# A branch hint at the top of the item loops of a four-layer attention and feed-forward kernel

## The diff under test

The helper's loop is opened on the program object for the one engine that calls `steps`, and its back edge is hinted. [...] The body, the number of turns and the items written out are the same. Loops that other functions open themselves are left as they were.

```diff
             turns = (n - 6) // 4
-            with eng.Fori(0, turns) as t:
+            with nc.Fori(0, turns, engines=[eng.engine], hint_back_edge=True) as t:
                 for k in range(2, 6):
                     body((2 * t + k // 2, k % 2), lambda k: True)
```

## The program it belongs to

```python
x = x + _L0_xattn_ref(_layernorm(x), ctx, ctx, distances, ...)   # 16 heads, log-distance bias, softmax
x = x + _L0_ffn_ref(_layernorm(x), weight)                       # Hadamard, 4-bit rows, ternary weight
x = x + _L1_xattn_ref(_layernorm(x), ctx, ctx, mask, ...)        # masked attention
x = x + _L1_ffn_ref(_layernorm(x), w1, conv_w, conv_b, w2)       # ternary linear, conv1d, silu, linear
x = x + _L2_xattn_ref(_layernorm(x), ctx, ...)                   # causal attention
x = x + _L2_ffn_ref(_layernorm(x), W1, b1, W2, b2)               # 8 experts by position
x = x + _L3_xattn_ref(_layernorm(x), ctx, ctx, mask, ...)        # masked attention
x = x + _L3_ffn_ref(_layernorm(x), ...)                          # self-attention, then top-2 of 8 experts
```

## Baseline

| | |
|---|---|
| median of three runs | 3304.86 us (3302.09 to 3309.88) |
| span of the profiled execution | 3300.3 us |
| TensorE matmul busy | 2709.1 us (82%), 46829 instructions |
| VectorE busy | 2158.1 us (65%), 6318 instructions |
| ScalarE busy | 1557.8 us (47%), 3530 instructions |
| GpSimd busy | 738.4 us (22%), 999 instructions |
| chain that ended last | PE 61%, DVE 18%, issue 10%, POOL 4%, ACT 3% |

### One profiled run, no edit

The page is one execution under the profiler, slowest core; times in us unless marked ns, Lnnn a source line. Parts: engine busy times, 40 slices in busy tenths (PEclk is TensorE's granted clock), DMA queues, the critical chain, the costliest instruction groups (busy, mean ns, idle before and its releaser), DMA issues.

```text
span 3300.3 us, 123504 instructions
## 1 busy us (share of the span) xinstructions
PE 2709.1 (82%) x46829; PEld 1872.5 (57%) x46829; DVE 2158.1 (65%) x6318; ACT 1557.8 (47%) x3530; POOL 738.4 (22%) x999
## 2 busy tenths in 40 slices
PE   2999985899988997999989599992899993229994
PEld 1777764677663444777744466661566662217773
DVE  5777769677766776777742577777677775702223
ACT  3555554455553334565553255557455553303331
POOL 1333310333320000000001232330000002755552
PEclk9999986899999998999989799996899995559997
DMA  7333341222240000000000111113100002112215
GB/s 213 86 84 84 82 126 50 55 52 52 49 140 1 0 0 12 11 10 10 11 2 0 20 20 20 21 21 92 36 21 21 22 20 73 49 44 74 63 42 165
DMA packets 247825, 161.41 MB, mean 49 GB/s; under 512 B 135893, under 2 KB 221819, under 8 KB 246663
## 3 DMA queue, kind: packets, MB, share of 16 engines
q1 hardware_dynamic: 238470, 145.67, 17.1%
q0 software_dynamic: 9216, 13.88, 1.3%
HBM read 107.89 MB, written 56.82 MB: 50 GB/s over the span
## 4 chain that ended last, share of the span: by engine, by line
PE 61%; DVE 18%; issue 10%; POOL 4%; ACT 3%; SPq 2%; DMA 1%; ACTq 1%; DVEq 0%; POOLq 0%
PE ps L586 10%; PE ps L523 7%; DVE negmax L1307 6%; PE ps L532 6%; PE ps L731 5%; PE ps L863 4%; PE ps L853 4%; POOL slots L1839 4%; PE ps L606 3%; PE ps L572 3%; PE ps L505 3%; DVE qk L1341 2%; PE ps L601 2%; DVE rec L1339 2%; PE ps L562 2%
## 5 line engine op out<-in xcount | busy, mean ns | idle before, releaser
L1307 DVE TENSOR_REDUCE negmax<-ps 128x4 f32<-128x480 f32 (+1 forms) x1280 | 790.8, 659 | 247.0 <-PE ps L532 230.4
L941 ACT ACTIVATE ex<-ps 120x1024 f32<-120x1024 f32 (+1 forms) x640 | 660.0, 1033 | 176.1 <-PE ps L572 176.0
L1790 POOL TENSOR_SCALAR ffb<-ffb 128x480 bf16<-128x480 int32 (+1 forms) x128 | 232.4, 1816 | 617.1 <-PE ps L572 489.2
L562 PE MATMUL ps<-qk 32*120 32x128 f32 (+1 forms) x10240 | 358.3, 278 | 0.0
L926 ACT COPY mT<-ps 128x128 bf16<-128x128 bf16 x320 | 85.2, 266 | 575.6 <-PE ps L538 575.6
L586 PE MATMUL ps<-ex,vpad 120*32 120x128 f32 (+1 forms) x10240 | 348.9, 277 | 2.3 <-issue 1.4
L562 PEld LDWEIGHTS ps<-qk 32*120 32x120 f32 (+1 forms) x10240 | 312.6, 183 | 0.0
L586 PEld LDWEIGHTS ps<-ex,vpad 120*32 120x32 f32 (+1 forms) x10240 | 261.4, 110 | 56.1 <-issue 53.2
L1839 POOL DMA_INDIRECT slots<-xw,slot_of x128 | 132.2, 1033 | 582.7 <-DVEq L1685 541.3
L1288 DVE SCALAR_TENSOR_TENSOR qk<-ps,cols,cpack 128x480 f32<-128x480 f32 (+1 forms) x320 | 228.8, 715 | 40.7 <-ACT qk L920 40.6
L532 PE MATMUL ps<-qk 32*128 32x480 bf16 (+1 forms) x1280 | 251.7, 388 | 2.3 <-DVE qk L1288 1.7
(11 more groups left out here) (242 smaller groups left out, 5044.9 us busy)
## 6 DMA issues: line engine op xcount, KB each, us to landing
ffb<-b_dram SPq DMA_DIRECT2D x256, 90.0 KB, 2.2
ctxT<-in_ctxT SPq DMA_DIRECT2D x256, 60.0 KB, 1.8
ffb<-in_mask SPq DMA_DIRECT2D x256, 60.0 KB, 1.9
slots<-xw SPq DMA_DIRECT2D x1, 10560.0 KB, 31.1
h_all<-slots SPq DMA_DIRECT2D x40, 264.0 KB, 2.8
z<-xw SPq DMA_DIRECT2D x1, 8192.0 KB, 24.5
b_dram<-bparts SPq DMA_DIRECT2D x64, 90.0 KB, 1.8
w_sb<-in_L_W SPq DMA_DIRECT2D x2, 2048.0 KB, 10.7
```

Source lines behind the costliest of these rows:

```text
L562: pe.matmul(bank(g)[:, k * P:(k + 1) * P], kblk[of, j, k * nk:(k + 1) * nk], qs[of, j, :], start=False, stop=False, skip_group_check=True)
L941: act.activation(ex[0:nk, j, c * 1024:(c + 1) * 1024], b_ps[c][0:nk, :], ACT.Exp).then_inc(S["e_ready"], 1)
L1307: dve.tensor_reduce(negmax[:, j, HG * g:HG * g + HG], a_ps[g % 2][:, 0:HG * nk].rearrange("p (a n) -> p a n", a=HG), AX.X, ALU.max, negate ...
L1790: pool.tensor_scalar(mask4[:, j, :, :].rearrange("p c n -> p (c n)"), raw[:, j, :, :].rearrange("p c n -> p (c n)"), 0.0, MASKED, ALU.is_e ...
```

## A guess before measuring

It took TensorE, almost without gaps, to bound the attentions, with VectorE late in the second. Hints of 0.08 to 0.15 us over 78 turns make 6 to 12 us, partly hidden, so 7 us: 3312 us, range 3293 to 3324.

## On the chip

Run time stayed within half a per cent, up by 0.44%.

The changed kernel took 3319.89 us (median; 3314.62 to 3325.20) against 3304.86 us (3302.09 to 3309.88) before: a ratio of 1.0044 with a 95% interval of 1.0031 to 1.0057, so 15 us slower. The profiled execution has a span of 3315.5 us against 3300.3 us.

A forecast was written before the change was run, and what follows sets the result against it.

The forecast's parts named there:

- Slower, because there is nothing to fetch in a turn: All hinted loops: bodies stay resident, so the hint only adds sequencer instructions per turn; slower by over 0.2%, chance 0.44.
- The way to a faster kernel that the prediction weighed: Top of each turn, where TensorE or VectorE has a gap of 0.23 us; faster by over 0.2%, chance 0.22.
- The price per turn: Top of each of 78 turns: the hint's added instructions cost 0.08 to 0.15 us, together 6 to 12 us.
- the 0.23 us gap: Loop turn in the attentions: TensorE's extra time, VectorE's issue; whole gap with branch and register arithmetic, 0.23 us.
- The predicted 7 us: Whole kernel: the net loss taken from 6 to 12 us over 78 turns, part hiding where other engines have slack.

## Review

### Why the prediction was right, and where its sum was wrong

The main cause of the 15 us is the hint in VectorE's loops. With the hint on VectorE alone the kernel took 3316.93 us against 3302.72 us, nearly the whole loss; with the hint on TensorE alone it took 3310.13 us, most of that by a lower clock; with the hint on ScalarE, GpSimd and SyncE alone it took 3301.76 us, no loss.

- **Slower, because there is nothing to fetch in a turn: right.** The prediction read from the 89 packets of the busiest instruction queue and from turn gaps well under a load's 1.8 us that the loop bodies stay resident. After the change it is still 89 packets, and a turn is no shorter in any attention or in the convolution loop: 24.91 us became 24.97 us in the first attention. The way to a faster kernel that the prediction weighed does not show here: VectorE's gap at the top of a turn grew from 0.23 to 0.28 us. Its longest there in the kernel before, of those put down to issue, is 0.36 us, a fifth of a load's 1.8 us. That the gap is a refill after the branch was the author's estimate: no run shows it, and none shows a wait for code that the hint took away.
- **The price per turn: too high.** The prediction took 0.08 to 0.15 us for each of 78 turns, a third to two thirds of the 0.23 us gap. Measured are about 0.04 us, which is little more than the 31 to 39 ns that the trace records for a hint. And it is VectorE's hint that lengthens an attention's turn: with VectorE hinted in some attentions only, those turns grew by 0.02 to 0.06 us and the others by none, while with TensorE hinted alone no attention turn grew. The turns of the attentions come to about 3 us, and all turns to about 4 us and not to 6 to 12.
- **The missing term: what is behind the loop.** The prediction looked for waits for code only in the turns, and concluded that there was little for the hint to change. VectorE now stops for 1.40 us behind the first attention's loop, for 1.84 us behind the Hadamard loop and for 2.58 us at the entry to the expert stage, 5.8 us that the kernel before hasn't. These stops were there in all three kernels that hinted VectorE in these loops (1.28 to 1.43, 1.68 to 1.84 and 2.58 to 2.59 us), and in none of the five others, one of which had a plain instruction in the hint's place on every engine. A packet of code that came early in the loop without VectorE's hint (at 1321.8 us in the third attention of the kernel before) did not come there with it, and at each stop VectorE went on 1.73 to 1.95 us after a packet of code had started, about the 1.8 us of a small load. This holds with the hint on VectorE alone, so the packet is VectorE's. The hint changes what is loaded while the loop runs, and the code behind it is then waited for: in the third attention's loop, no packet against one, and 2.58 us of wait at the entry to the stage behind it.
- **The other missing term: TensorE's clock.** The mean granted clock fell from 0.9102 to 0.9080. On one chip the kernel before had runs of 3299.4 to 3303.6 us at 0.912 and of 3312.9 and 3313.6 us at 0.905, about 1.7 us for each 0.001 (12 us over 0.007), so 0.0022 is worth about 4 us by this estimate. The changed kernel's fastest run, 3314.62 us at 0.912, is still 11 to 15 us over those of before at that clock.

The terms are 3 us of turns in the attentions, 1 us in the convolution loop (33.55 us a turn became 33.70 us, six turns; with VectorE's hint alone it stayed at 33.56 us, with TensorE's alone it was 33.65 us), 5.8 us of stops and 4 us of clock: 14 us of the 15. No run shows that they simply add up. Part of the Hadamard stop seems to be won back: right behind it VectorE is 7.0 us later than in the kernel before, and 45 us further on, in the second attention, 4.4 us later; of the kernels without the stop three won back 1.0 to 1.5 us there and one lost 2.8 us.

The predicted 7 us were half of the loss, made up of one term that was overpriced and without the two that weighed more. The direction and the resident loop bodies were reasoned; that the time fell inside the range is in part luck, since two terms that the prediction did not have brought more of it than the one that it had.

Open is why hinted kernels get less clock. With TensorE hinted alone no attention turn grew and the four stops were absent, and the kernel still took 3310.13 us against 3302.72 us at a clock of 0.9073; in its profile TensorE ran at half clock (0.50) some 10 us further into the third attention, after five microseconds in which it was as busy as before. In all three kernels with VectorE's hint in the first attention 1.6 to 1.7 us were lost at the start of that stage, before VectorE's first hint, at a granted clock of 0.50 to 0.63 from 76 to 78 us, and in none of the others, which had 1.00 there; no run shows why. With VectorE hinted in the second, fourth and fifth attentions only, where no stop followed, it was 3309.50 us against 3301.91 us, of which the turns explain 1.5 us and the clock about 2 us.

As measured, the costs of single engines do not add up: VectorE's and TensorE's alone are 14.2 and 7.4 us, and all hints together 15.0 us. At equal clock they do. A straight line of time on granted clock through all the runs, with a level for each kernel and one slope for all (1.9 us for each 0.001), gives VectorE's hint 10.4 us, TensorE's 1.8 us, the other three engines' -0.4 us, and all hints together 12 us, each give or take about 1 us. VectorE's loops with a stop behind them (7.2 us) and its other loops (4.1 us) then add up to its whole, too. This is an estimate: it takes the clock's price to be the same in every kernel, and says nothing on why the clock is lower.

### What to carry to other kernels

Look for waits at the top of the turns before hinting a loop: here the trace showed none as long as a load (0.36 us at most on VectorE, of the gaps put down to issue, against 1.8 us), the busiest instruction queue moved 89 packets with the hint and without it, and the hint only cost. Price such a change behind the loop as well as in the turn: here a packet of code that used to come during the loop came behind it, and VectorE's stops there (5.8 us) were about twice what the attentions' turns lost (3 us). Test engines one by one: here VectorE's hint cost 14.2 us, TensorE's 7.4 us, and those of the three others nothing.

### What the runs showed of the hardware that was not expected

- A hint that saves nothing still moves code loading: VectorE met stops of 1.3 to 2.6 us in straight code behind hinted loops, the last of them at the entry to the stage that follows. At each it went on 1.73 to 1.95 us after a packet of code had started.
- One plain instruction on every engine at the top of each turn cost 0.37% (3314.12 us): 0.05 to 0.14 us on an attention's turn, where the hint cost 0.04 us. Not every such instruction lies on the path: the hint on TensorE alone (31 ns) lengthened no attention turn.
- The third attention can begin at 0.89 or at 0.50 of TensorE's full clock after five microseconds of equal busy time, and the difference is 282 against 197 matmuls in the next 15 us. In one kernel the time went with the clock from 3303.60 us at 0.912 to 3324.18 us at 0.904, more than the whole change.
